# Three of four row tiles normalised by GpSimd in two batches, experts picked by max and max_index, and another order of products in the first expert tile

**Profile.** The page is one execution under the profiler, slowest core; times in us unless marked ns, Lnnn a source line. Parts: engine busy times, 40 slices in busy tenths (PEclk is TensorE's granted clock), DMA queues, the critical chain, the costliest instruction groups (busy, mean ns, idle before and its releaser), DMA issues.

```text
span 442.6 us, 8499 instructions
## 1 busy us (share of the span) xinstructions
PE 385.6 (87%) x2555; PEld 245.7 (56%) x2556; DVE 269.9 (61%) x551; ACT 244.7 (55%) x419; POOL 186.1 (42%) x170
## 2 busy tenths in 40 slices
PE   7879868878877989168899999999999999999991
PEld 3565545755854756136566666666566666666550
DVE  4598799799788897999887333333333333333320
ACT  1394694896699784764675444444444444444330
POOL 2130638448274136044355444444444444444222
PEclk9989999999899999569999999999999999999997
DMA  7877618396055299965578899877787777778533
GB/s 284 336 295 283 253 47 286 110 422 205 38 190 181 100 324 370 382 249 97 121 117 132 142 142 140 140 142 131 130 142 131 133 132 133 139 130 139 84 47 49
DMA packets 58539, 77.97 MB, mean 176 GB/s; under 512 B 41552, under 2 KB 41552, under 8 KB 54544
## 3 DMA queue, kind: packets, MB, share of 16 engines
q1 hardware_dynamic: 46080, 49.83, 38.0%
q0 software_dynamic: 8736, 20.45, 27.3%
q10 hardware_dynamic: 3696, 7.34, 4.4%
HBM read 49.04 MB, written 18.87 MB: 153 GB/s over the span
## 4 chain that ended last, share of the span: by engine, by line
PE 52%; DVE 5%; DMA 1%; issue 1%; ACT 1%; POOLq 0%; DVEq 0%; ACTq 0%
PE pH L1568 30%; PE pY L1592 17%; PE pB L1579 3%; PE pB L1448 1%; DMA rows<-x_in,y_tmp 1%; DVE x_in L902 1%; DVE w_lo L536 1%; DVE second_space L982 1%; ACT w_hi L1007 0%; POOLq L64 0%; DVE wqT L895 0%; DVE xn L897 0%; DVE a L929 0%; PE pY L1599 0%; PE pH L1545 0%
## 5 line engine op out<-in xcount | busy, mean ns | idle before, releaser
L508 POOL DMA_INDIRECT rows<-x_in,y_tmp x39 | 63.7, 1633 | 122.5 <-ACT x_in L1247 90.5
L1568 PE MATMUL pH<-w_hi,a 128*128 x416 | 101.6, 313 | 1.7 <-DVE a L929 1.7
L1592 PE MATMUL pY<-w_hi,first_space 128*128 x234 | 76.0, 379 | 2.4 <-ACT first_space L1240 2.2
L1568 PE MATMUL pH<-w_lo,a 128*128 x208 | 65.0, 312 | 0.0
L1235 ACT ACTIVATE first_space<-first_space 128x352 f16<-128x352 f32 x39 | 19.4, 496 | 73.1 <-DVE first_space L958 73.1
L504 POOL DMA_INDIRECT xn<-xn_rows,y_tmp x39 | 43.1, 1106 | 34.2 <-DVE y_tmp L914 18.8
L1568 PEld LDWEIGHTS pH<-w_hi,a 128*128 128x128 f16 x416 | 40.7, 98 | 23.9 <-issue 2.7
L1568 PE MATMUL pH<-w_hi,xn 128*128 x208 | 50.8, 313 | 0.0
L958 DVE SCALAR_TENSOR_TENSOR first_space<-pH,first_space 128x352 f32<-128x352 f32 x39 | 20.4, 523 | 48.3 <-PE pH L1568 46.8
L941 DVE COPY first_space<-pB 128x384 f16<-128x384 f16 x39 | 13.9, 356 | 57.7 <-PE pB L1579 55.9
L1592 PE MATMUL pY<-w_lo,first_space 128*128 x117 | 44.3, 379 | 0.0
(11 more groups left out here) (232 smaller groups left out, 777.7 us busy)
## 6 DMA issues: line engine op xcount, KB each, us to landing
w_stage<-wexp SPq DMA_DIRECT2D x8, 1088.0 KB, 10.2
w_lo<-wexp SPq DMA_DIRECT2D x6, 1088.0 KB, 6.9
w_hi<-w_turned SPq DMA_DIRECT2D x4, 1024.0 KB, 7.1
w_hi<-w_t SPq DMA_DIRECT2D x4, 1024.0 KB, 5.6
w_hi<-x_t SPq DMA_DIRECT2D x4, 1024.0 KB, 6.1
rows<-w_hi ACTq DMA_DIRECT2D x4, 1024.0 KB, 6.0
x_in<-x_t SPq DMA_DIRECT2D x3, 1024.0 KB, 4.9
xn_rows<-w_lo ACTq DMA_DIRECT2D x3, 1024.0 KB, 10.9
```

Source lines behind the costliest of these rows:

```text
L508: g.indirect_dma_start(out=rows, out_offset=bass.IndirectOffsetOnAxis(ap=ids, axis=0), in_=y_out[:, j, :], in_offset=None, compute_op=ALU. ...
L1568: last = pe.matmul(pH[part][:, 0:H], xT[j][:, half + k, :], weights(ws, e, lo, lo + H), start=(k == 0 and m == 0), stop=(k == KD - 1 and m ...
L1592: last = pe.matmul(pY[0][:, :], hs[:, k, :], weights(ws, e, lo, lo + D), start=(k == 0 and m == 0), stop=(k == KH - 1 and m == 2))
```

**Old kernel.**

- time, median of 3: 445.87 us
- profiled execution, its own time: 444.38 us
- its span: 442.6 us
- TensorE busy: 385.6 us (87%)
- VectorE busy: 269.9 us (61%)
- ScalarE busy: 244.7 us (55%)
- GpSimd busy: 186.1 us (42%)

**Task.**

```python
# B, S, D = 4, 512, 512; I = 256; E, H = 8, 352; two experts of eight per row
x = x + tanh(g_xattn) * smooth_quant_mlp(layernorm(x), fside, ctx)   # per batch, int8-rounded operands
xn2 = layernorm(x)
scores = einsum('btd,ed->bte', xn2, Wg)
topk_s, topk_i = top_k(scores, 2)
probs = softmax(topk_s)
for e in range(8):
    h = silu(xn2 @ W1[e].T) * (xn2 @ W2[e].T)
    y = y + w[..., e] * (h @ W3[e].T)          # w: probs put at topk_i
x = x + tanh(g_ffn) * y
```

**Patch.**

- In batches 2 and 3, VectorE normalises row tile 0 of x and GpSimd tiles 1 to 3 (before: VectorE 0 and 1, GpSimd 2 and 3).
- The two best experts of a row come from `max` and `max_index`, one instruction each for each of 16 row tiles, four tiles at a time: batch 2 in round 5, batch 1 in round 4, batch 0 in round 5 where half a split of a low half stood, and batch 3 behind its scores. One comparison over 256 elements then gives both one-hot arrays. The half split is now made behind the gap. The two multiply and reduce pairs that pick the positions are one pair over both experts.
- The first product group of the first expert tile takes its twelve products ordered by half (high by high, high by low, low by high), and waits for the low halves of x only ahead of the last four.

```diff
-GAP_STEP = 6 * TOPK
+GAP_STEP = 2
...
-        pref = small("pref", E)
+        iota_e = small("iota_e", E)
         ohs = a_flat[:, 0:TOPK * ne].rearrange("p (k i e) -> p k i e", k=TOPK, e=E)
-        tmp_e, sc2, pos_e = (a_flat[:, (TOPK + i) * ne:(TOPK + i + 1) * ne].rearrange("p (i e) -> p i e", e=E) for i in range(3))
-        late_t = a_flat[:, (TOPK + 3) * ne:(TOPK + 3) * ne + NT * E].rearrange("p (t e) -> p t e", e=E)
+        tmp_e = a_flat[:, TOPK * ne:2 * TOPK * ne].rearrange("p (k i e) -> p k i e", k=TOPK, e=E)
+        pos_e = a_flat[:, 2 * TOPK * ne:(2 * TOPK + 1) * ne].rearrange("p (i e) -> p i e", e=E)
+        late_t = a_flat[:, 0:NT * E].rearrange("p (t e) -> p t e", e=E)
...
-        top, pick, prob, pos, tile_of, slot_of, tile_x = (pair(i) for i in range(7))
+        prob, pos, tile_of, slot_of, tile_x = (pair(i) for i in range(2, 7))
...
+        xn_flat = xn[:, :, :].rearrange("p t d -> p (t d)")
+        best = xn_flat[:, 3 * D:3 * D + NTOK * E].rearrange("p (i e) -> p i e", e=E)
+        best_at = xn_flat[:, 3 * D + NTOK * E:3 * D + 2 * NTOK * E].bitcast(U32).rearrange("p (i e) -> p i e", e=E)
...
-            g.iota(pref[:, :], pattern=[[-1, E]], base=E, channel_multiplier=0,
+            g.iota(iota_e[:, :], pattern=[[1, E]], base=0, channel_multiplier=0,
...
                 wait(g, "x_rstd_s", b + 1)
                 wait(g, "xq_turn", KD * b)
-                for t in range(2, T):
+                for t in range(1, T):
                     g.tensor_scalar(xn[:, t, :], x_in[:, t, :], x_mv[:, t, 0:1], x_rstd[:, t:t + 1],
                                     ALU.subtract, ALU.mult).then_inc(s["xn_s"], 1)
...
+            def best_experts(b):
+                v.wait_ge(s["xq_turn"], KD * B)
+                v.wait_ge(s["score_s"], b + 1)
+                for i in range(T * b, T * b + T):
+                    v.max(out=best[:, i, :], in_=scores[:, i, :]).then_inc(s["best_s"], 1)
+                v.wait_ge(s["best_s"], T * best_done[0] + T)
+                for i in range(T * b, T * b + T):
+                    v.max_index(out=best_at[:, i, :], in_max=best[:, i, :], in_values=scores[:, i, :]).then_inc(s["best_at_s"], 1)
+                best_done[0] += 1
+
+            best_done = [0]
...
@@ -787,6 +803,8 @@
                 second_out(r - 2, 1)
                 if r > 1:
                     second_weight_chunk(r, 0)
+                if r == B + 1:
+                    best_experts(B - 2)
                 second_out(r - 2, 2)
                 second_stats(r - 2, range(1))
                 second_out(r - 2, 3)
...
                 first_gate(r - 1, 0)
                 first_gate(r - 1, 1)
                 if r > 0:
-                    first_norm(r, range(2))
+                    first_norm(r, range(2 if r == 1 else 1))
                 first_out(r - 1, 0)
                 if r == 1:
                     first_norm(r, range(2, 3))
@@ -823,13 +841,15 @@
...
                 second_col_max(r - 1, 1)
                 second_ratio(r - 1)
                 first_col_max(r, range(2))
+                if r == B:
+                    best_experts(1)
                 second_smooth(r - 1)
                 first_col_max(r, range(2, KD))
                 first_ratio(r)
                 if r == 0:
                     first_smooth(0)
                 if r == B + 1:
-                    split_low_part(2, 1, 0)
+                    best_experts(0)
                     for half_h in h_rows:
                         v.memset(half_h[:, H:HP], 0.0).then_inc(s["h_pad_s"], 1)
                     v.tensor_copy(ident_h, ident[:, :]).then_inc(s["h_pad_s"], 1)
...
-            v.wait_ge(s["score_s"], B)
+            best_experts(B - 1)
...
-            def over_e(ap):
-                return ap.rearrange("p (i a) -> p i a", a=1).to_broadcast([P, NTOK, E])
-
-            pref_b = pref[:, :].rearrange("p (a e) -> p a e", a=1).to_broadcast([P, NTOK, E])
-            for k in range(TOPK):
-                src = scores if k == 0 else sc2
-
-                step(v.tensor_reduce(top[:, k, :], src[:, :, :], X, ALU.max))
-                step(v.tensor_tensor(tmp_e[:, :, :], src[:, :, :], over_e(top[:, k, :]), ALU.is_equal))
-                step(v.tensor_tensor(tmp_e[:, :, :], tmp_e[:, :, :], pref_b, ALU.mult))
-                step(v.tensor_reduce(pick[:, k, :], tmp_e[:, :, :], X, ALU.max))
-                step(v.tensor_tensor(ohs[:, k, :, :], pref_b, over_e(pick[:, k, :]), ALU.is_equal))
-                if k == 0:
-                    step(v.scalar_tensor_tensor(out=sc2[:, :, :], in0=ohs[:, 0, :, :], scalar=-BIG, in1=scores[:, :, :],
-                                                op0=ALU.mult, op1=ALU.add))
+            v.wait_ge(s["best_at_s"], NTOK)
+            best_b = best_at[:, :, 0:TOPK].rearrange("p (i a) k -> p k i a", a=1).to_broadcast([P, TOPK, NTOK, E])
+            iota_eb = iota_e[:, :].rearrange("p (a b e) -> p a b e", a=1, b=1).to_broadcast([P, TOPK, NTOK, E])
+            step(v.tensor_tensor(ohs, iota_eb, best_b, ALU.is_equal))
             v.tensor_tensor(used[:, 0:NTOK, :], ohs[:, 0, :, :], ohs[:, 1, :, :], ALU.add).then_inc(s["used_s"], 1)
-            step(v.tensor_tensor(gap, top[:, 1, :], top[:, 0, :], ALU.subtract))
+            step(v.tensor_tensor(gap, best[:, :, 1], best[:, :, 0], ALU.subtract))
             assert n_rt[0] == GAP_STEP
+            split_low_part(2, 1, 0)
             split_low_part(2, 1, 1)
 
...
-            for k in range(TOPK):
-                step(v.tensor_tensor(tmp_e[:, :, :], ohs[:, k, :, :], pos_e[:, :, :], ALU.mult))
-                step(v.tensor_reduce(pos[:, k, :], tmp_e[:, :, :], X, ALU.add))
+            pos_b = pos_e.rearrange("p (a i) e -> p a i e", a=1).to_broadcast([P, TOPK, NTOK, E])
+            step(v.tensor_tensor(tmp_e, ohs, pos_b, ALU.mult))
+            step(v.tensor_reduce(pos, tmp_e, X, ALU.add))
...
             def up(t, e, j, turn, part):
                 if part == 0:
-                    if isinstance(t, int) and t < TURNED:
+                    if isinstance(t, int) and t == 0:
+                        pe.wait_ge(s["xh_s"], 2)
+                    elif isinstance(t, int) and t < TURNED:
                         pe.wait_ge(s["x_lo_s"], t + 1)
...
-                for k in range(KD):
+                halves = ((0, w_hi), (0, w_lo), (KD, w_hi))
+                products = [(k, m) for k in range(KD) for m in range(3)]
+                if part == 0 and isinstance(t, int) and t == 0:
+                    products = [(k, m) for m in range(3) for k in range(KD)]
+                for n, (k, m) in enumerate(products):
+                    half, ws = halves[m]
                     lo = k * 2 * H + part * H
-                    for m, (half, ws) in enumerate(((0, w_hi), (0, w_lo), (KD, w_hi))):
-                        last = pe.matmul(pH[part][:, 0:H], xT[j][:, half + k, :], weights(ws, e, lo, lo + H),
-                                         start=(k == 0 and m == 0), stop=(k == KD - 1 and m == 2))
+                    if part == 0 and isinstance(t, int) and t == 0 and (k, m) == (0, 2):
+                        pe.wait_ge(s["x_lo_s"], 1)
+                    last = pe.matmul(pH[part][:, 0:H], xT[j][:, half + k, :], weights(ws, e, lo, lo + H),
+                                     start=(n == 0), stop=(n == 3 * KD - 1))
                 last.then_inc(s["up" if part else "up0"], 1)
```

More of the change, by code:

```diff
@@ L230, in build_program @@
             wl0 wl1 wl0_1 wl1_1 wl0_3 wl1_3 wl0_4 wl1_4 wl0_6 wl1_6 wl0_7 wl1_7 whi_s wlo_s
-            rt exp_s used_s prefix table idx_s te_s table_free
+            best_s best_at_s rt exp_s used_s prefix table idx_s te_s table_free
             h_pad_s gather0 gather1 gather2 xg_turn xh_s x_hi_s x_lo_s xT0 xT1 xT2 up0 up gate_s_s h_ready hr_hi_s hr_lo_s pTt h_hi_s h_lo_s down y_ready add0 add1 add2 init_s"""
```

**Effect.** Run time went down by 0.83%.

| | before | after |
|---|---|---|
| time, median (runs) | 445.87 us (5) | 442.45 us (5) |
| lowest to highest | 445.16 to 446.48 | 440.21 to 443.22 |
| ratio, 95% interval | | 0.9917 (0.989 to 0.9943) |
| profiled execution, its own time | 444.38 us | 440.21 us |
| its span | 442.6 us | 438.4 us |

The change saves 3.4 us by the medians. The profiled execution of after is the fastest of its five, so the two traces differ by more, 4.2 us. Measured once more beside other runs of before, with 12 runs, the same kernel stands at 0.9954 (0.9928 to 0.9981), 2.0 us. Where a ratio is given, the saving in us beside it is worked out from the ratio; the medians can differ from it (here 444.2 against 445.46, 1.3 us). Both intervals hold 2.5 to 3.2 us.

A forecast was written before the change was run, and what follows sets the result against it. VectorE was taken to set the pace near the changed parts, with TensorE's 39 expert tiles unchanged afterwards. Savings of 1.1 + 1.3 - 0.2 = 2.2 us gave 443.6 us, range 442.2 to 445.6 us.

The forecast's parts named there:

- Normalising: In batches 2 and 3, one tile fewer on VectorE releases 0.6 to 0.7 us; 1.1 us for both batches together.
- GpSimd's third tile: In batch 2, its added tile of 2.07 us would end near 78.1 or 78.3, ahead of the transposes at 79.01.
- Net 1.3 us: VectorE's routing steps from the last score to the prefix work, the moved half split included, would save 1.3 us net.
- The picking: Behind the last score, four maxima, four index searches, one 256-wide comparison and the gap take 1.7 us instead of 3.8.
- the positions: In the routing on VectorE, two wide position steps in place of four save about 0.4 us.
- Searches for batches 1 and 2: They fall mostly into VectorE's waits on GpSimd; 0.2 us is charged.
- First expert tile: It could start 0.8 us sooner, but the next tile waits for VectorE until 204.45; worth 0.
- the split's term: Half split moved behind the maxima and searches costs 1.2 us; batch 0's searches take its place before a 0.91 us wait.

**Why the prediction had the direction right and the size too small.**

The forecast was 443.6 us (2.2 us saved) with 442.2 to 445.6 as range. The median was 442.45 us against 445.87, 3.4 us saved; the ratio 0.9917 is worth 3.7 us, just beyond the range. A second measurement of the same kernel gave 2.0 us (ratio 0.9954).

**The main cause** is fixed and was forecast in kind: VectorE's chain of small steps in the routing became shorter, and its part of the normalising too. With only the normalising moved the kernel took 1.6 us less than before (ratio 0.9964); with everything but the normalising, 1.65 us less (0.9963). Each of the two is known to about 1.1 us, so the sizes of the steps come from the traces: the new picking of the two best experts saves 1.9 us, wherever the half split of the weights' low half stands, the position steps (one wide pair in place of two) save 0.4, the normalising 0.9, and the split's new place costs 0.27. The searches for batches 1 and 2 cost 0.06. The sum is 2.9 us.

**Normalising, 1.1 us forecast: 0.9 measured.** The forecast took one tile off VectorE at half of what two cost, 0.72 us each. Two tiles side by side with GpSimd take 1.45 us, but one alone takes 0.99: the first of them is slowed, the second isn't. Each of the two batches gained 0.45 us. GpSimd's third tile was done in time, 0.48 us ahead of the transposes in both batches, as forecast.

**The step that failed: "Net 1.3 us" for the routing.** The picking was sized well: from the last scores to the difference of the two best the old steps take 3.98 us and the new ones 2.04, where 3.8 and 1.7 had been put down, and the positions gave the forecast 0.4. The error was in the half split, which the change moves from ahead of the last scores to behind them. It was charged 1.2 us at its new place and given nothing at its old one, because VectorE then waited 0.91 us there anyway. But the split itself put off the end of that wait. VectorE waited for GpSimd's power (the instruction that makes the reciprocal deviations), and the power took 1.99 us beside the split and 1.04 to 1.08 without it. Moving the split alone, in the kernel before, made the power 1.04 us and brought the last scores 0.94 us nearer to the variance, though VectorE then stood idle for 1.17 us at that place; putting it back in the kernel after made the power 1.99 us again. So the routing part is worth 2.0 us and not 1.3 (1.9 + 0.4 - 0.27).

The section "Who interferes with whom" of the Trainium skill's page "SBUF — State Buffer" says that a VectorE instruction with two SBUF inputs contends with a GpSimd instruction that reads SBUF, and that the port pair they share is an exclusive lock. The traces agree: the split has two SBUF inputs, it ended at 174.13, and the power that started beside it at 173.02 ended at 175.01, 0.9 us later.

**Searches for batches 1 and 2, 0.2 us charged: 0.06 measured.** They fit almost wholly into waits on GpSimd.

**First expert tile, worth 0 forecast: 0 measured.** It starts 0.52 us nearer to its high half (0.8 had been put down), yet the second tile starts 5.92 us behind that half with either order, since VectorE's split and the two probability products stand ahead of the second tile's low half.

**What is left.** The fixed steps make 2.9 us, the two measurements 3.4 (3.7 by the ratio) and 2.0. The difference fits what TensorE's half-clock stretches do; that they make all of it is not shown. Between the two first profiles they come out in favour of the change. In batch 3 TensorE's transposes of a took 1.94 us at the half clock in before and 1.12 us at the full one in after, which brought after 1.5 us further ahead; a stretch at 151 to 154 us took 0.4 us back. The change does not remove the stretch of batch 3: the four other profiles with the new normalising have it (granted clock 0.63 from 116 to 120 us in the second profile of the kernel after). That the first profile lacks it is luck.

A second place is the 18 filler matmuls (of constants, their result unused) ahead of the first expert tile. They took 5.40, 5.46 and 5.51 us in the three profiles with the old picking, and 5.71, 6.39, 6.49 and 6.51 us in four with the new one and the split behind the last scores, 0.8 us more on average. What they take goes by when the granted clock rises from 0.50 to 1.00 after the first of them: 3.1 to 3.3 us in the three, 3.7 and 5.1 to 5.4 us in the four. In a fifth profile with the new picking, with the split put back, it rose after 2.1 us and the fillers were shorter than in any other; there the gather's landing set the start of the tile instead, 5.07 us after its issue. Whether the change makes these 0.8 us, or chance does, was not tried and stays open. If the change makes them, 2.9 - 0.8 us is near the 2.0 of the second measurement, and that this lies so near the forecast 2.2 is luck: the 0.9 us missing from the split's term and the loss at the fillers, which the forecast doesn't have, nearly cancel.

**What to carry to other kernels.**

A wait just behind an instruction may end later because of it: before calling a moved instruction's old place free, compare the duration of the thing waited for with the same instruction in other rounds (here 1.99 us against 1.01 or 1.02 in three earlier rounds). A long chain of small dependent steps on one engine is worth replacing by fewer wide ones where what follows waits for it; of the 4.1 us that the first profile of after was ahead at the end of the routing's small steps, 3.9 were left at the second expert tile, while the four later profiles with the new picking lost 0.9 to 1.2 us against before between these steps and the first expert tile. Where VectorE and GpSimd work side by side, price one instruction fewer by the second of a pair, not by the mean of the two.

**What was not expected of the hardware.**

- One float32 tile of 128x512 normalised by VectorE beside GpSimd takes 0.98 to 1.00 us, and two take 1.43 to 1.45: the price of sharing is paid by the first. The second takes 0.54 us, as much as a tile of batch 1 with no GpSimd work beside it (0.53). The same section of the Trainium skill's page "SBUF — State Buffer" lets tensor_scalar contend with GpSimd in its two-port modes; that only the first of a pair is slowed is what the traces show.
- MAX8 on 128x8 goes by in about 0.09 us and the pair MATCH_VALUE_LOAD and FIND_INDEX8 in about 0.15 us when they follow each other: the picks of one batch's four row tiles cost 1.1 us with the waits between, less than four dependent steps of 128x128 (0.32 us each).
- The same kernel's runs spread over 4.8 us (440.37 to 445.19), more than the change is worth; the fixed part shows only by distances between landmarks of one engine.
